# Two attention layers on eight cores: float32r split matmuls against plain float32 matmuls

## The chip, the cores and the metric

The kernel runs on one Trainium2 chip, on 8 cores in two dies of four. Every core computes one image of the batch by itself; nothing is exchanged. The metric is the device time of the slowest core in microseconds. Three runs of the kernel before took 491.0, 491.01 and 492.02 us.

## The reference

x has 8 images of 512 channels by 1024 pixels. There are two layers.

```
layer 0:  xn = group_norm(x, 32 groups) * gn_w + gn_b
          q, k, v = qkv_w @ xn + qkv_b         (8 heads of 64 channels)
          p = softmax(q^T k / sqrt(64))        (1024 x 1024 for each head)
          x = (x + proj_w @ (p v) + proj_b) / sqrt(2)
layer 1:  the same without a norm, output x + proj_w @ (p v) + proj_b
```

## The kernel before

One core holds its image as `acc` (128 partitions, 4 channel chunks, 1024 pixels) in float32. The heads are worked in 4 pairs. A step is one pair and one block of 128 query pixels, so a layer has 32 steps. In each step TensorE makes the scores of the next step for both heads (L345, float32, 64 rows of the array for each head, side by side), VectorE the row maxima (L572), ScalarE the exponentials with their row sums (L455), VectorE the inverse (L577), GpSimd the scaling (L756). VectorE turns 32x32 blocks (L588), and 16 DMAs on SyncE's queue carry a quarter's blocks into `probs_t` (L266). PV (L376, float32, one head on each half of the array's columns) comes once for every two steps. The last quarter of a layer is turned by TensorE instead (L361).

The order of all else is written out by hand in `schedule`: for each step a list of small units, of the kinds `q` and `k` (one pair, one half of the pixels), `v` (two pairs, 256 pixels), `pv` and `proj` (one pair, a quarter of the pixels, half of the output channels). Each small unit takes one of two PSUM banks (`ps_small`) in turn and waits for it in `start_small`. TensorE runs `scores(step + 1)` and then the units of `step`. ScalarE empties q, k, v and pv units, VectorE adds proj units into `acc` (L598). PSUM has three slots for scores, and `scores` waits for the exponential that frees one (L341).

The projections are made of float32r matmuls. Each float32 operand is kept as a rounded part HI and a remainder LO, and three products are summed: HI by HI, HI by LO, LO by HI. So a q or k unit is 12 matmuls of 512 columns (L313), a v unit 24 of 256 columns (L327), a proj unit 6 of 256 columns (L391). The parts come about like this:
- Weights: a DMA of 256 KB into `w_stage` (first four: into `probs_t`), ScalarE rounds (L512), GpSimd subtracts (L766). `WEIGHTS` says in which step. Later loads are issued on ScalarE's queue (L213).
- x: VectorE makes HI (L670 in layer 0, L676 in layer 1); the remainders are made half by GpSimd (L761), half by VectorE (L681).
- PV's result: ScalarE empties the bank twice, into `o_hi` and `o_sum` (L480, L481), GpSimd subtracts (L772), and `o_split` releases the projection.

The prologue loads x, takes statistics for the group norm on VectorE (L619 to L666), with two small matmuls that average over groups (L398, L404) and a power on GpSimd (L777); normalised x is written by ScalarE (`raw`, L508) and by VectorE (L670). Then come the first k unit, the first q unit and the second k unit, and the first scores.

Of the kernel before, what the change touches and what calls it, by code (L numbers as in the profile page):

```python
# [6 lines left out]
F32R = mybir.dt.float32r  # L7
# [4 lines left out]
P = 128  # L12
# [6 lines left out]
HI, LO = 0, 1  # L19
QUAD = 32  # L20

K_ORDER = (0, 2, 1, 3)
# [11 lines left out]
def schedule(layer):  # L34
# [14 lines left out]
    for p in range(PAIRS):  # L49
        for quarter in range(4):  # L50
# [16 lines left out]


WEIGHTS = [("k", 1, 0), ("q", 1, 1), ("v", 2, 3), ("v", 3, 4), ("o", 0, 5), ("k", 2, 6), ("q", 2, 8), ("o", 1, 11),
           ("k", 3, 13), ("o", 2, 18), ("q", 3, 19), ("v", 4, 20), ("v", 5, 21), ("k", 4, 24), ("q", 4, 25), ("o", 3, 27)]  # L70


# [12 lines left out]
def build(nc, x, w, b, gn, pb, y):  # L85
# [9 lines left out]
    with ExitStack() as ctx:  # L95
# [18 lines left out]
        o_sum = sb("o_sum", [P, 2, 256])  # L114
        o_hi = sb("o_hi", [P, 2, 256], F32R)
        ident = sb("ident", [P, P])
        o_lo = sb("o_lo", [P, 2, 256], F32R)
# [33 lines left out]
        o_out = sem("o_out")  # L151
        o_split = sem("o_split")
        act_own = sem("act_own")
        w_first = [sem(f"w_first{n}") for n in range(4)]
        stage_ready = [sem(f"stage_ready{i}") for i in range(2)]
        stage_used = [sem(f"stage_used{i}") for i in range(2)]
        w_hi = sem("w_hi")
        w_ready = {n: sem(f"w_ready_{n}") for n in "qkvo"}
# [9 lines left out]
        x_ready = [sem(f"x_ready{n}") for n in range(2)]  # L168
        x_hi = sem("x_hi")
        x_split = [[sem(f"x_split{half}_{n}") for n in range(2)] for half in range(2)]  # L170
# [10 lines left out]
        FIRST_W = [("k", 0), ("q", 0), ("v", 0), ("v", 1)]  # L181
        raw = blocks[0][:].rearrange("p t c h b i -> p (t c h b i)").rearrange("p (c t) -> p c t", c=KC)

        def hi_count(layer, half, c):

            return (2 * layer + half) * KC + c + 1

        def late(c):

            return c // (KC // 2)  # L190

        def first_w(n):

            return pt[0][:].rearrange("p a c h i -> p (a c h i)")[:, n * BANK:(n + 1) * BANK].rearrange("p (k m) -> p k m", k=KC)

        def w_tile(kind, pair, part):

            if kind == "v":
                return wv[:, part, :, pair % 2 * P:(pair % 2 + 1) * P]
            return wo[pair % 2][:, part] if kind == "o" else wt[kind][:, part]  # L200

        def passes(layer):

            used = [found for found in WEIGHTS if found[1] < PAIRS or layer + 1 < LAYERS]
            return [(len(WEIGHTS) * layer + n, *found) for n, found in enumerate(used)]

        every_pass = [(n, kind, layer * PAIRS + pair) for layer in range(LAYERS) for n, kind, pair, _ in passes(layer)]

        def load_stage(queue, n):

            found = [(kind, g) for m, kind, g in every_pass if m == n]
            for kind, g in found:
                queue.dma_start(stage[n % 2][:].rearrange("p k m -> p (k m)"), w[g, :, KINDS.index(kind), :]).then_inc(stage_ready[n % 2], 16)  # L213
# [30 lines left out]
        def _(sp):  # L244
# [4 lines left out]
            for n, (kind, pair) in enumerate(FIRST_W):  # L249
                sp.dma_start(first_w(n).rearrange("p k m -> p (k m)"), w[pair, :, KINDS.index(kind), :]).then_inc(w_first[n], 16)  # L250
            sp.dma_start(bias[:], b.rearrange("t p j -> p t j")).then_inc(params, 16)
            sp.dma_start(gnw[:], gn[0]).then_inc(params, 16)
            sp.dma_start(gnb[:], gn[1]).then_inc(params, 16)
            sp.dma_start(obias[:], pb.rearrange("l p c -> p l c")).then_inc(params, 16)
            for n in range(2):
                load_stage(sp, n)
# [22 lines left out]
        def _(pe):  # L279
# [14 lines left out]
            def project_qk(layer, key):  # L294

                kind, pair, half = key
                fresh = kind == "k" and pair == 0
                if half == 0:

                    pe.wait_ge(w_ready[kind], 1).then_inc(w_ready[kind], -1)  # L300
                out = start_small(layer, key)
                if fresh:
                    terms = [(wl, HI, k) for k in range(KC) for wl in (HI, LO)] + [(HI, LO, k) for k in K_ORDER]
                else:
                    terms = [(wl, xl, k) for k in K_ORDER for wl, xl in ((HI, HI), (HI, LO), (LO, HI))]
                for n, (wl, xl, k) in enumerate(terms):
                    if fresh and xl == LO:

                        pe.wait_ge(x_split[half][late(k)], 1).then_inc(x_split[half][late(k)], -1)
                    elif fresh and wl == HI:  # L310

                        pe.wait_ge(x_hi, hi_count(layer, half, k))
                    last = nc.tensor.matmul(out[:], wt[kind][:, wl, k, :], xs[:, xl, k, halves[half]], start=n == 0, stop=n == len(terms) - 1)  # L313
                last.then_inc(to_act, 1)

            def project_v(layer, key):

                _, two, n = key
                if n == 0:

                    pe.wait_ge(w_ready["v"], 2).then_inc(w_ready["v"], -2)
                out = start_small(layer, key)
                terms = [(wl, xl, k) for k in K_ORDER for wl, xl in ((HI, HI), (LO, HI), (HI, LO))]
                for i in range(2):
                    pixels = slice((2 * n + i) * P, (2 * n + i + 1) * P)
                    for m, (wl, xl, k) in enumerate(terms):
                        last = nc.tensor.matmul(out[:, i * 256:(i + 1) * 256], xs[:, xl, k, pixels], wv[:, wl, k, :], start=m == 0, stop=m == len(terms) - 1)  # L327
                last.then_inc(to_act, 1)
# [51 lines left out]
            def project_out(layer, key):  # L380

                _, p, quarter, part = key
                if quarter == 0 and part == 0:

                    pe.wait_ge(w_ready["o"], 1).then_inc(w_ready["o"], -1)
# [53 lines left out]
        def _(act):  # L439
# [3 lines left out]
            def own(instruction):  # L443

                instruction.then_inc(act_own, 1)
                act.wait_ge(act_own, 1).then_inc(act_own, -1)

# [26 lines left out]
            def keep_o(layer, key):  # L474
# [5 lines left out]
                nc.scalar.activation(o_hi[:, quarter % 2, :], ps_m[n][:, 0:256], ACT.Identity, bias=bias_at(layer, p, 2))  # L480
                own(nc.scalar.activation(o_sum[:, quarter % 2, :], ps_m[n][:, 0:256], ACT.Identity, bias=bias_at(layer, p, 2)))  # L481
                act.sem_inc(small_free[n], 1)
                act.sem_inc(o_out, 1)

            def keep_turned(layer, u):

                act.wait_ge(to_act, 1).then_inc(to_act, -1)
                nc.scalar.activation(turned_place(u, 0), turned_from(layer, u, 0), ACT.Copy).then_inc(turned_out[0], 1)

            def take(layer, key):  # L490
# [6 lines left out]
                elif key[0] == "turn":  # L497
                    keep_turned(layer, key[1])

            def finish(layer, pixels, c):  # L500
# [3 lines left out]
                                     scale=oscale[:, layer:layer + 1]).then_inc(out_ready if layer + 1 == LAYERS else x_ready[late(c)], 1)  # L504

            def normalise(half, c):

                nc.scalar.activation(raw[:, c, halves[half]], acc[:, c, halves[half]], ACT.Identity, bias=coef_b[:, c:c + 1], scale=coef_a[:, c:c + 1]).then_inc(x_ready[late(c)], 1)  # L508

            def round_w(kind, pair, source):  # L510

                nc.scalar.activation(w_tile(kind, pair, HI), source, ACT.Copy).then_inc(w_hi, 1)  # L512

            def next_stage(n):

                act.wait_ge(stage_used[n % 2], 1).then_inc(stage_used[n % 2], -1)
                load_stage(act, n + 2)

            for n, (kind, pair) in enumerate(FIRST_W):

                act.wait_ge(w_first[n], 16)
                round_w(kind, pair, first_w(n))

            act.wait_ge(coef_ready, 1)
            for half in range(2):
                for c in range(KC):
                    normalise(half, c)
            for key in (FIRST_K, FIRST_Q, SECOND_K):
# [332 lines left out]
```

## Time and profile before

| | |
|---|---|
| median of three runs | 491.01 us |
| profiled execution | 489.56 us, span of its slowest core 487.8 us |
| spans of the cores | 484.5 to 487.8 us |
| mean granted TensorE clock of the cores | 0.990 to 0.996 |
| PEclk line of the page | 9 (90% or more) in 38 of 40 slices, 8 in two of the last four |
| DMA engines' share in the loop | mostly 0.6 to 1.0 |

The span goes from the first to the last instruction of the slowest core. TensorE appears as PE (matmuls) and PEld (weight loads, which overlap matmuls). Ends of matmuls are modelled, so the distance between starts tells more of the pace than the length. In the timeline a row merges neighbouring instructions of one line: start, time from its start to its last end, engine, line, operation, operands, count, and in brackets the idle time before it and what ended it.

### The profile page before, as it was taken

How to read it: one execution, taken by the hardware profiler on the slowest of the kernel's cores; microseconds unless marked ns; L12 is line 12 of the kernel's file. 1: busy time of each engine (PE TensorE's matmuls, PEld its weight loads, DVE VectorE, ACT ScalarE, POOL GpSimd, SP SyncE). 2: the span in 40 equal slices, each digit the busy share in tenths (PEclk: the TensorE clock that was granted, in tenths of full speed). 3: DMA queues.
4: the chain of work that ended last, by engine and by line, in shares of the span. 5: the costliest groups of instructions: out<-in, count | busy, mean ns of one | idle time of the engine just before them, and what ended most of it. 6: DMA issues, size and time to landing. Idle time of an engine off the chain costs nothing. (4 is left out here: it accounts for less than half of the span.)

```text
span 487.8 us, 8504 instructions; the slowest of 8 cores (484.5 to 487.8 us)
## 1 busy us (share of the span) xinstructions
PE 447.2 (92%) x2756; PEld 293.3 (60%) x2756; DVE 372.5 (76%) x496; ACT 252.5 (52%) x437; POOL 221.1 (45%) x211
## 2 busy tenths in 40 slices
PE   0289999999999999987999999999999999988995
PEld 0157766666566656644876766666666666644584
DVE  3684776888888868899565577688888887888842
ACT  1434565555555655645543556555554654444464
POOL 1452545555544654654342445554554553345421
PEclk9999999999999999999999999999999999999898
DMA  8500487997887899888600169799798795777753
GB/s 196 107 1 1 91 187 178 214 199 173 196 208 174 180 191 191 199 204 212 148 1 1 14 134 208 173 210 214 143 222 203 159 206 134 171 176 165 177 151 127
DMA packets 32171, 76.08 MB, mean 156 GB/s; under 512 B 10112, under 2 KB 11136, under 8 KB 32128
## 3 DMA queue, kind: packets, MB, share of 16 engines
q1 hardware_dynamic: 28384, 68.73, 59.3%
q10 hardware_dynamic: 3744, 6.82, 9.2%
q8 instruction: 22, 0.36, 0.3%
q14 instruction: 21, 0.17, 0.1%
HBM read 10.51 MB, written 2.10 MB: 26 GB/s over the span
## 5 line engine op out<-in xcount | busy, mean ns | idle before, releaser
L756 POOL TENSOR_SCALAR probs<-probs,row_inv 128x1024 f32<-128x1024 f32 x120 | 134.8, 1123 | 203.4 <-POOLq L755 102.1
L572 DVE TENSOR_REDUCE neg_max<-ps_scores 128x1 f32<-128x1024 f32 x128 | 154.9, 1212 | 76.7 <-DVEq L571 76.1
L455 ACT ACTIVATE probs<-ps_scores,neg_max 128x1024 f32<-128x1024 f32 x120 | 134.2, 1119 | 135.4 <-ACTq L451 134.6
L588 DVE STREAM_TRANSPOSE probs_blocks<-probs 128x1024 f32<-128x1024 f32 x120 | 146.9, 1224 | 0.0
L345 PE MATMUL ps_scores<-k_heads,q_heads 64*128 64x512 f32 x512 | 129.5, 625 | 10.0 <-ACT probs L455 7.4
L376 PE MATMUL ps_small<-probs_t,v_pixels 128*64 128x256 f32 x1024 | 117.2, 382 | 2.0 <-issue 1.1
L376 PEld LDWEIGHTS ps_small<-probs_t,v_pixels 128*64 128x64 f32 x1024 | 73.1, 137 | 36.8 <-issue 2.7
L345 PEld LDWEIGHTS ps_scores<-k_heads,q_heads 64*128 64x128 f32 x512 | 44.4, 187 | 60.0 <-issue 44.2
L391 PEld LDWEIGHTS ps_small<-o_hi,w_o 128*128 128x128 f32 x256 | 44.1, 191 | 36.4 <-issue 36.1
L391 PE MATMUL ps_small<-o_hi,w_o 128*128 128x256 f32 x256 | 61.6, 305 | 1.1 <-PEq L285 1.1
L313 PE MATMUL ps_small<-xs,w_k 128*128 128x512 f32 x192 | 49.7, 409 | 7.0 <-DVE xs L670 6.1
L598 DVE TENSOR_TENSOR acc<-ps_small,acc 128x512 f32<-128x512 f32 x64 | 42.6, 666 | 13.2 <-DVEq L596 12.7
L327 PEld LDWEIGHTS ps_small<-w_v,xs 128*128 128x128 f32 x384 | 47.0, 191 | 6.2 <-issue 6.1
L327 PE MATMUL ps_small<-w_v,xs 128*128 128x256 f32 x384 | 49.0, 285 | 0.0
L313 PEld LDWEIGHTS ps_small<-xs,w_k 128*128 128x128 f32 x192 | 36.5, 196 | 19.0 <-DVE xs L670 7.4
L313 PE MATMUL ps_small<-xs,w_q 128*128 128x512 f32 x192 | 47.5, 396 | 0.0
L313 PEld LDWEIGHTS ps_small<-xs,w_q 128*128 128x128 f32 x192 | 35.1, 188 | 14.5 <-issue 7.6
L391 PE MATMUL ps_small<-o_lo,w_o 128*128 128x256 f32 x128 | 36.3, 284 | 0.0
L772 POOL TENSOR_TENSOR o_lo<-o_sum,o_hi 128x256 fp32r<-128x256 f32 x32 | 24.0, 749 | 16.3 <-POOLq L771 16.3
L391 PEld LDWEIGHTS ps_small<-o_lo,w_o 128*128 128x128 f32 x128 | 24.5, 192 | 0.2
L455 ACT ACTIVATION_READ_ACCUMULATOR probs<-ps_scores,neg_max 128x1 f32 x120 | 23.1, 192 | 0.0
L480 ACT ACTIVATE o_hi<-ps_small,bias 128x256 fp32r<-128x256 f32 x32 | 15.0, 468 | 12.3 <-ACTq L478 12.3
(64 smaller groups left out, 240.4 us busy)
## 6 DMA issues: line engine op xcount, KB each, us to landing
probs_t<-probs_blocks SPq DMA_DIRECT2D x480, 128.0 KB, 3.4
w_stage<-w ACTq DMA_DIRECT2D x26, 256.0 KB, 5.1
acc<-x SPq DMA_DIRECT2D x8, 256.0 KB, 5.9
probs_t<-w SPq DMA_DIRECT2D x4, 256.0 KB, 9.0
y<-acc SPq DMA_DIRECT2D x4, 256.0 KB, 2.7
y<-acc SPq DMA_DIRECT2D x8, 128.0 KB, 1.9
w_stage<-w SPq DMA_DIRECT2D x2, 256.0 KB, 5.8
bias<-b SPq DMA_DIRECT2D x1, 12.0 KB, 8.0
```

The source lines that it names most:

```text
L313: last = nc.tensor.matmul(out[:], wt[kind][:, wl, k, :], xs[:, xl, k, halves[half]], start=n == 0, stop=n == len(terms) - 1)
L327: last = nc.tensor.matmul(out[:, i * 256:(i + 1) * 256], xs[:, xl, k, pixels], wv[:, wl, k, :], start=m == 0, stop=m == len(terms) - 1)
L345: last = nc.tensor.matmul(ps_s[(first + h) % SLOTS][:, halves[half]], qs[rows, p % 2, qb * P:(qb + 1) * P], ks[rows, p % 2, halves[half]], ...
L376: last = nc.tensor.matmul(out[h * D:(h + 1) * D, 0:256], vst[:, p, c, h * D:(h + 1) * D], pt[quarter % 2][:, :, c, h, :].rearrange("p a (b ...
L391: last = nc.tensor.matmul(out[:, i * 256:(i + 1) * 256], wo[p % 2][:, wl, 2 * part + i, :], o[:, quarter % 2, :], start=n == 0, stop=n == 2)
L455: nc.scalar.activation(probs_of(layer, u), ps_s[n % SLOTS][:], ACT.Exp, bias=neg_max[:, u % 2:u % 2 + 1], accum_out=row_sum[:, u % 2:u % 2 ...
L480: nc.scalar.activation(o_hi[:, quarter % 2, :], ps_m[n][:, 0:256], ACT.Identity, bias=bias_at(layer, p, 2))
L572: nc.vector.tensor_reduce(neg_max[:, u % 2:u % 2 + 1], ps_s[(2 * layer * STEPS + u) % SLOTS][:], AX_X, ALU.max, negate=True).then_inc(max_ ...
L588: done = nc.vector.transpose(blocks[g % 3][:, :, :, u % 2, u // 2 % 2, :].rearrange("p t c i -> p c t i"), probs_of(layer, u).rearrange("p ...
L598: add = nc.vector.tensor_tensor(at, ps_m[n][:].rearrange("p (c q) -> p c q", c=2), at, ALU.add)
L756: nc.gpsimd.tensor_scalar(probs_of(layer, u), probs_of(layer, u), row_inv[:, u % 8:u % 8 + 1], 1.0, ALU.mult, ALU.mult).then_inc(probs_rea ...
L772: nc.gpsimd.tensor_tensor(o_lo[:, quarter % 2, :], o_sum[:, quarter % 2, :], o_hi[:, quarter % 2, :].bitcast(F32), ALU.subtract).then_inc( ...
```

## The change

The q, k, v and output projections become plain float32 matmuls of `xs`, `wt`, `wv`, `wo` and `o_out`: 4 in a q or k unit (512 columns), 8 in a v unit and 2 in a proj unit (256 columns). All HI and LO parts, their instructions and semaphores are gone. Weights go by DMA right into their places: two buffers each for q, k and v, four for o; twelve loads are issued at the start on SyncE's queue, the others on ScalarE's queue when the last reader of the buffer is done (`next_weights`). In the prologue VectorE takes the deviation from PSUM and copies the mean later, bias scaling comes after the normalisations, VectorE normalises chunks 0 and 2 and ScalarE chunks 1 and 3, straight into `xs`, and the four small parameter loads move from SyncE's queue to ScalarE's.

```diff
-        xs = sb("xs", [P, 2, KC, T], F32R)
+        xs = sb("xs", [P, KC, T])
-        wt = {n: sb(f"w_{n}", [P, 2, KC, P], F32R) for n in "qk"}
-        wv = sb("w_v", [P, 2, KC, 2 * P], F32R)
-        wo = [sb(f"w_o{i}", [P, 2, KC, P], F32R) for i in range(2)]
-        stage = [sb(f"w_stage{i}", [P, KC, P]) for i in range(2)]
+        wt = {n: [sb(f"w_{n}{i}", [P, KC, P]) for i in range(2)] for n in "qk"}
+        wv = [sb(f"w_v{i}", [P, KC, 2 * P]) for i in range(2)]
+        wo = [sb(f"w_o{i}", [P, KC, P]) for i in range(PAIRS)]
...
+            for kind, g in (("k", 0), ("q", 0), ("v", 0), ("v", 1), ("k", 1), ("q", 1), ("v", 2), ("v", 3), ("o", 0), ("o", 1), ("o", 2), ("o", 3)):
+                load(sp, kind, g)
... project_qk
-                for n, (wl, xl, k) in enumerate(terms):
-                    last = nc.tensor.matmul(out[:], wt[kind][:, wl, k, :], xs[:, xl, k, halves[half]], start=n == 0, stop=n == len(terms) - 1)
+                for k in range(KC):
+                    if kind == "k" and pair == 0:
+                        engine, count = x_made(layer, k)
+                        pe.wait_ge(xs_ready[half][engine], count)
+                    last = nc.tensor.matmul(out[:], wt[kind][pair % 2][:, k, :], xs[:, k, halves[half]], start=k == 0, stop=k == KC - 1)
... project_v
+                    for k in range(KC):
+                        last = nc.tensor.matmul(out[:, i * 256:(i + 1) * 256], xs[:, k, pixels], wv[two][:, k, :], start=k == 0, stop=k == KC - 1)
... project_out
-                    pe.wait_ge(o_split, 1).then_inc(o_split, -1)
+                    emptied(layer, ("pv", p, quarter))
-                    for n, (wl, o) in enumerate(((HI, o_hi), (HI, o_lo), (LO, o_hi))):
-                        last = nc.tensor.matmul(out[:, i * 256:(i + 1) * 256], wo[p % 2][:, wl, 2 * part + i, :], o[:, quarter % 2, :], start=n == 0, stop=n == 2)
+                    last = nc.tensor.matmul(out[:, i * 256:(i + 1) * 256], wo[p][:, 2 * part + i, :], o_out[:, quarter % 2, :], start=True, stop=True)
... scalar engine
-                nc.scalar.activation(o_hi[:, quarter % 2, :], ps_m[n][:, 0:256], ACT.Identity, bias=bias_at(layer, p, 2))
-                own(nc.scalar.activation(o_sum[:, quarter % 2, :], ps_m[n][:, 0:256], ACT.Identity, bias=bias_at(layer, p, 2)))
+                nc.scalar.activation(o_out[:, quarter % 2, :], ps_m[n][:, 0:256], ACT.Identity, bias=bias_at(layer, p, 2)).then_inc(small_free[n], 1)
+            def next_weights(layer, key):
+                g = layer * PAIRS
+                if key[0] in "qk" and key[2] == 1:
+                    used = [(key[0], g + key[1] + 2)]
+                elif key[0] == "v" and key[2] == 3:
+                    used = [("v", g + 2 * key[1] + 4), ("v", g + 2 * key[1] + 5)]
+                elif key[0] == "pv" and key[1] > 0 and key[2] == 2:
+                    used = [("o", g + key[1] - 1 + PAIRS)]
+                elif key == FIRST_K and layer > 0:
+                    used = [("o", g + PAIRS - 1)]
...
+            act.wait_ge(acc_ready[0], 32)
+            act.dma_start(gnw[:], gn[0]).then_inc(params, 16)
...
+                for c in range(1, KC, 2):
+                    normalise(half, c)
+            act.wait_ge(biases_ready, 1)
... vector engine
+                nc.vector.tensor_tensor(cvar[:], moments[:, :, 0], ps_m[bank[0, ("norm", "mean")]][:, 0:2 * KC].rearrange("p (c s) -> p c s", s=2)[:, :, 0],
+                                        ALU.subtract).then_inc(dve_own, 1)
+            for half in range(2):
+                for c in range(0, KC, 2):
+                    normalise(half, c)
             own(nc.vector.tensor_scalar(bias[:, :, 0], bias[:, :, 0], SCALE, None, ALU.mult))
...
+                        keep_x(0, c)
... gpsimd: rest_x, rest_w, rest_o and their calls removed
```

## Rows read from the trace of the kernel before

**Rows 1.** The page, part 1: each engine's busy us, share of the span, instructions.
```profile
PE 447.2 (92%) x2756; PEld 293.3 (60%) x2756; DVE 372.5 (76%) x496; ACT 252.5 (52%) x437; POOL 221.1 (45%) x211
```

**Rows 2.** The page's groups: shapes, count, busy us, mean ns, idle us before, releaser.
```profile
L345 PE MATMUL ps_scores<-k_heads,q_heads 64*128 64x512 f32 x512 | 129.5, 625 | 10.0 <-ACT probs L455 7.4
L376 PE MATMUL ps_small<-probs_t,v_pixels 128*64 128x256 f32 x1024 | 117.2, 382 | 2.0 <-issue 1.1
...
L313 PE MATMUL ps_small<-xs,w_k 128*128 128x512 f32 x192 | 49.7, 409 | 7.0 <-DVE xs L670 6.1
```

**Rows 3.** Timeline, TensorE, from the first scores of layer 1.
```profile
263.10 1.99 PE L345 MATMUL ps_scores<-k_heads,q_heads 64*128 64x512 f32 x8 [0.86 <-ACT k_heads L463]
...
265.01 3.01 PE L313 MATMUL ps_small<-xs,w_q 128*128 128x512 f32 x12
...
267.87 3.03 PE L327 MATMUL ps_small<-w_v,xs 128*128 128x256 f32 x24
...
270.83 1.99 PE L345 MATMUL ps_scores<-k_heads,q_heads 64*128 64x512 f32 x8
```

**Rows 4.** Timeline, TensorE's weight loads within two steps' scores.
```profile
123.83 0.19 PEld L345 LDWEIGHTS ps_scores<-k_heads,q_heads 64*128 64x128 f32 x2 [0.24 <-issue]
...
124.25 0.19 PEld L345 LDWEIGHTS ps_scores<-k_heads,q_heads 64*128 64x128 f32 x2 [0.24 <-issue]
...
263.63 0.19 PEld L345 LDWEIGHTS ps_scores<-k_heads,q_heads 64*128 64x128 f32 x2 [0.23 <-issue]
264.06 0.19 PEld L345 LDWEIGHTS ps_scores<-k_heads,q_heads 64*128 64x128 f32 x2 [0.23 <-issue]
```

**Rows 5.** Timeline: a projection and the unit behind it, PV units, transposes.
```profile
119.64 0.39 PE L391 MATMUL ps_small<-o_hi,w_o 128*128 128x256 f32 x1
...
120.45 2.91 PE L313 MATMUL ps_small<-xs,w_k 128*128 128x512 f32 x12
...
126.11 3.67 PE L376 MATMUL ps_small<-probs_t,v_pixels 128*64 128x256 f32 x32
...
238.41 1.91 PE L361 MATMUL ps_scores<-ident,probs_blocks 128*128 128x128 f32 x16
...
242.17 7.13 PE L376 MATMUL ps_small<-probs_t,v_pixels 128*64 128x256 f32 x64 [0.42 <-PEq L285]
```

**Rows 6.** Timeline of the prologue.
```profile
14.71 0.16 DVE L636 COPY gmean<-ps_small 128x4 f32<-128x4 f32 x1 [1.01 <-DVEq L634]
...
18.63 1.14 DVE L662 TENSOR_TENSOR coef_a<-rstd,gnw 128x4 f32<-128x4 f32 x1 [1.57 <-POOL rstd L777]
...
20.23 1.16 DVE L666 TENSOR_TENSOR coef_b<-gnb,coef_b 128x4 f32<-128x4 f32 x1
21.31 0.16 DVE L701 TENSOR_SCALAR bias<-bias 128x8 f32<-128x8 f32 x1
...
22.00 3.86 DVE L670 TENSOR_SCALAR xs<-acc,coef_a,coef_b 128x512 fp32r<-128x512 f32 x4 [0.15 <-DVEq L567]
...
22.60 3.11 PE L313 MATMUL ps_small<-xs,w_k 128*128 128x512 f32 x6 [5.85 <-DVE xs L670]
...
25.91 2.60 PE L313 MATMUL ps_small<-xs,w_k 128*128 128x512 f32 x6 [0.20 <-DVE xs L670]
...
28.35 2.91 PE L313 MATMUL ps_small<-xs,w_q 128*128 128x512 f32 x12
...
34.39 0.47 PE L313 MATMUL ps_small<-xs,w_k 128*128 128x512 f32 x1 [0.63 <-PEq L309]
...
35.72 1.99 PE L345 MATMUL ps_scores<-k_heads,q_heads 64*128 64x512 f32 x8 [0.86 <-ACT k_heads L463]
```

**Rows 7.** Timeline: scores behind a step without PV, late in layer 0.
```profile
209.96 1.99 PE L345 MATMUL ps_scores<-k_heads,q_heads 64*128 64x512 f32 x8 [1.85 <-ACT probs L455]
```

**Rows 8.** Timeline: ScalarE and GpSimd behind the last PV unit.
```profile
479.24 0.47 ACT L481 ACTIVATE o_sum<-ps_small,bias 128x256 f32<-128x256 f32 x1
...
480.06 0.74 POOL L772 TENSOR_TENSOR o_lo<-o_sum,o_hi 128x256 fp32r<-128x256 f32 x1 [2.73 <-POOLq L771]
```

More of the change, by code:

```diff
@@ L6 @@
 F32 = mybir.dt.float32
-F32R = mybir.dt.float32r
 ALU = mybir.AluOpType
@@ L150, in build @@
         to_dve = sem("to_dve")
[L151 to L158, printed above, removed]
+        w_loaded = {n: [sem(f"w_loaded_{n}{i}") for i in range(PAIRS if n == "o" else 2)] for n in "qkvo"}
         acc_ready = [sem(f"acc_ready{c}") for c in range(KC)]
@@ L167, in build @@
         coef_ready = sem("coef_ready")
-        x_ready = [sem(f"x_ready{n}") for n in range(2)]
-        x_hi = sem("x_hi")
-        x_split = [[sem(f"x_split{half}_{n}") for n in range(2)] for half in range(2)]
+        biases_ready = sem("biases_ready")
+        x_ready = sem("x_ready")
+        xs_ready = [[sem(f"xs_ready{half}_{name}") for name in ("dve", "act")] for half in range(2)]
         params = sem("params")
@@ L180, in build, with load, x_made @@
         OUTPUT = [halves[0], slice(3 * 256, T), slice(HALF, 3 * 256)]
[L181 to L213, printed above, removed]
+        def load(queue, kind, g):
+            if kind == "o":
+                place, landed_at = wo[g % PAIRS][:], w_loaded["o"][g % PAIRS]
+            elif kind == "v":
+                place, landed_at = wv[g // 2 % 2][:, :, g % 2 * P:(g % 2 + 1) * P], w_loaded["v"][g // 2 % 2]
+            else:
+                place, landed_at = wt[kind][g % 2][:], w_loaded[kind][g % 2]
+            queue.dma_start(place, w[g, :, KINDS.index(kind), :].rearrange("p (k m) -> p k m", k=KC)).then_inc(landed_at, 16)
+        def x_made(layer, c):
+            return (0, KC // 2 + c + 1) if layer else (c % 2, c // 2 + 1)
         def landings(g):
@@ L319, in project_v @@
                 if n == 0:
-                    pe.wait_ge(w_ready["v"], 2).then_inc(w_ready["v"], -2)
+                    pe.wait_ge(w_loaded["v"][two], 32 * (layer + 1))
                 out = start_small(layer, key)
-                terms = [(wl, xl, k) for k in K_ORDER for wl, xl in ((HI, HI), (LO, HI), (HI, LO))]
                 for i in range(2):
                     pixels = slice((2 * n + i) * P, (2 * n + i + 1) * P)
-                    for m, (wl, xl, k) in enumerate(terms):
-                        last = nc.tensor.matmul(out[:, i * 256:(i + 1) * 256], xs[:, xl, k, pixels], wv[:, wl, k, :], start=m == 0, stop=m == len(terms) - 1)
+                    for k in range(KC):
+                        last = nc.tensor.matmul(out[:, i * 256:(i + 1) * 256], xs[:, k, pixels], wv[two][:, k, :], start=k == 0, stop=k == KC - 1)
                 last.then_inc(to_act, 1)
@@ L498, in take @@
                     keep_turned(layer, key[1])
+                next_weights(layer, key)
             def finish(layer, pixels, c):
@@ L539, in _ @@
                         take(layer, key)
-                    for n, kind, pair, at in passes(layer):
-                        if at + 1 == step:
-                            next_stage(n)
-                    for n, kind, pair, at in passes(layer):
-                        if at == step:
-                            act.wait_ge(stage_ready[n % 2], 16).then_inc(stage_ready[n % 2], -16)
-                            round_w(kind, pair, stage[n % 2][:])
                     before = steps[layer][step]
@@ L696, in _ @@
             channel_variance()
+            keep_group_mean()
             group_variance()
@@ L734, in _ @@
                     for c in range(KC):
-                        split_hi(0, c)
-                    for c in range(KC // 2, KC):
-                        rest_x(layer + 1, 0, c, acc)
+                        keep_x(0, c)
                 for key in END_C:
@@ L741, in _ @@
                     for c in range(KC):
-                        split_hi(1, c)
-                    for c in range(KC // 2, KC):
-                        rest_x(layer + 1, 1, c, acc)
+                        keep_x(1, c)
         @block.gpsimd
```

127 lines of the change are left out of this document (25 added, 102 removed).

## The prediction

> **What bounds the kernel now.** I read the engines' shares first [rows 1]: TensorE is busy 447.2 of 487.8 us, VectorE 372.5, the others less. A busy share of a queue of matmuls can be padding, so I went on to the groups [rows 2] and to the waits: in the whole execution TensorE stands idle 10.0 us ahead of the scores (L345), the one place in the loop with idle time worth naming; the 22.6 us before its first projection [rows 6] is most of the rest. Then I read the timeline of one stretch start to start [rows 3], because a unit's cost to the queue is the distance from its start to the next unit's start, not its length. There q (L313) follows the scores at once, v (L327) follows q, scores follow v. TensorE's queue is the bound of nearly every step, and what a unit of q, k, v or of the output projection costs there is what this change is worth. Everything the change takes off ScalarE and GpSimd (o_sum, the roundings, the subtractions) lies beside that queue and is priced at nothing, as long as TensorE stays the longest.
>
> **What one float32 matmul costs.** The page counts 512 matmul records for L345 and 1024 for L376 [rows 2], and the program issues 256 and 512: a float32 matmul is two passes. Weight loads of the scores start at 263.63 and 264.06, and at 123.83 and 124.25 [rows 4]: 0.43 and 0.42 us for one pass of 512 columns; I use 0.425. The first pass takes 0.53 (263.10 to 263.63), so 0.10 is what a change of array shape costs, before and after alike; four passes with one such change on either side make 1.90, and 1.91 is measured (263.10 to 265.01) [rows 3]. For 256 columns one PV unit is 7.13 - 3.67 = 3.46 us for 16 passes, 0.216 each [rows 5]; half of 0.425 is 0.2125, and I use that.
>
> There is a doubt here, and it is the largest of the forecast. In both of these lines two matmuls run side by side, on half of the array's rows or columns each, while the new matmuls use all 128 by 128 alone. The only float32 work of that shape in the loop is the transposes: sixteen of 128 columns within 1.91 us [rows 5], at most 0.12 each, and a float32r matmul of 256 columns takes that long for twice the columns. So a single full-size float32 pass also streams at half the float32r rate. Bounds for a 512-column pass: 0.23, the pace of a float32r one [rows 3], and 0.53, the pace with a weight load in the open [rows 4]. I take 0.425: same columns, same type, and nearer to the transposes.
>
> **The sum over the loop.**
> - q and k: a unit is 12 float32r matmuls today, 265.01 to 267.87 = 2.86 us with 0.10 of the shape change in it: 2.76 [rows 3]. It becomes 4 matmuls of 2 passes, 8 x 0.425 = 3.40. There are 32 units; the 3 of the prologue are counted apart: 29 x 0.64 = +18.6.
> - v: 24 matmuls of 256 columns, 267.87 to 270.83 = 2.96, less 0.10 for the change to the scores: 2.86. It becomes 16 passes, 3.40. 16 x 0.54 = +8.6.
> - output projection: 6 matmuls, 119.64 to 120.45 = 0.81, less 0.10: 0.71 [rows 5]. It becomes 4 passes, 0.85. 64 units, 8 of them at the layers' ends counted apart: 56 x 0.14 = +7.8. In the short steps without PV late in a layer, the scores wait for the exponential anyhow (idle 1.85 us before 209.96) [rows 7]; there are two such waits in each layer, and each swallows its projection: 4 x 0.14 = -0.6.
>
> Weights now come straight into float32 tiles, two buffers for q, k and v, four for o. The same 32 transfers of 256 KB run, 20 instead of 26 of them issued by ScalarE, and the layer-1 ones go out as soon as the last reader is done, many steps early; I price them at 0. If one were late, the unit that reads it would stand still for about its landing time, some 5 us, once. Their cover is those steps. POOL's queue now holds only the scaling of probabilities; the scores of the next step don't wait for POOL, so nothing comes back on the path.
>
> Waits that are added: ScalarE's q, k takes wait for `biases_ready` once, behind two 128x4-sized VectorE instructions and four normalisations; that is over before the first k unit ends. The `emptied` wait in place of o_split asks for one ScalarE copy instead of two and a POOL subtraction; queued behind it is only TensorE's own stream.
>
> **The layers' ends.** Behind the last two PV units the projection's second bank is freed after two ScalarE copies; the second (o_sum) takes 0.47 us, then the subtraction 0.74 [rows 8]. Without them the second projection starts about 0.4 us earlier, and then the units go at VectorE's pace of adding, as before. Twice -0.4 = -0.8. The copies of x into xs and the low halves at the layer's boundary lie beside two PV units of 7.13 us [rows 5] and are late for nobody before or after.
>
> **The prologue.** The first projection starts at 22.60 [rows 6]. Off the chain go: the copy of the group mean (0.16 and its hand-over, 0.40 together), the slow form of two 128x4 instructions on VectorE, 1.14 and 1.16 instead of the 0.16 that the same size takes elsewhere, which ran while POOL subtracted weights (-2.0), and the two bias instructions between 21.31 and the first normalisation at 22.00 (-0.6); one hand-over is added (+0.2): 22.60 - 0.4 - 2.0 - 0.6 + 0.2 = 19.8. But TensorE starts at half pace: six float32r matmuls take 2.60 us at 25.91 where, from 28.35, twelve take 2.91, which is 1.2 against 2.4 GHz (the page's clock line shows no dip there). The rise came between these two rows, by my estimate some 5.2 us after the first matmul, and I assume the same again. Then three of the new matmuls run at 1.70 each (5.1), nine at 0.85 (7.6), the last pass starts at 32.1, ends 0.6 later (mean 0.625) [rows 2], and the copy of k and the hand-overs take 0.86 as today: scores at 33.6 to 33.8 instead of 35.72: -2.0. Were it cold throughout, +6 instead. The parameters' four small transfers move to ScalarE's queue at about 5 us, and are waited for at 18.2; x and 3 MB of weights share the engines with them. Priced at 0, up to +3 if they queue.
>
> **Sum:** 18.6 + 8.6 + 7.8 - 0.6 - 0.8 - 2.0 = +31.6 us. The profiled execution took 489.6, so 521.2; the median of the runs is 491.0, 1.4 above it, so 522.6.
>
> A rule to weigh: the Trainium skill, FP8 and Floating Point Precision, TensorE Precision Notes, says that true float32 takes four passes through the array. By that, with each pass at the pace of a float32r one, a projection goes from three passes to four, and the sum would be that of the third rival below; the trace counts two records per matmul, each longer, which comes out cheaper.
>
> **Rivals.**
> 1. *Hidden in the waits* (0.08). The longer units eat all 10.0 us of idle time ahead of the scores [rows 2] instead of 0.6: 522.6 - 9.4 = 513. For it: that idle time exists. Against it: it sits mostly in steps with one or two small projections, where only 0.14 each can go in, and the big units stand where TensorE never waits.
> 2. *A lone full-size float32 pass isn't slower than a float32r one* (0.04), the pace of L345 and L376 being that of two matmuls that share the array. Then q, k: 8 x 0.23 = 1.84, -0.92 x 29; v: 16 x 0.119 = 1.90, -0.96 x 16; projection 0.47, -0.24 x 56: -55.5, and -3.4 from the ends, waits and prologue. VectorE takes part of it back, busy 372.5 us [rows 1]; I leave two thirds: -39, 452. It decides below 0.36 us for a 512-column pass: the three sums hold 29 x 8 + 16 x 8 + 56 x 2 = 472 such passes, against 80.0 + 45.8 + 39.8 us of matmuls today and the 3.4. Against it: the transposes [rows 5].
> 3. *Four passes at full pace each* (0.05): q, k 16 x 0.23 = 3.68, +0.92 x 29; v 32 x 0.119 = 3.81, +0.95 x 16; projection 0.94, +0.23 x 56: +55, less 3.4: 542.
> 4. *Weight loads in the open* (0.03): every pass pays the 0.10. q, k +1.44 x 29, v +2.14 x 16, projection +0.54 x 56, less 3.4: +103, 594. Against it: in the loads of the scores the second and third pass don't pay it [rows 4].
> 5. *The change does no harm* (0.02): VectorE, busy 372.5 of the some 450 us of the two layers' loops, is the real bound and TensorE's starts only follow it; then +0, 491. Against it: scores start within 0.10 us of the end of the unit before them wherever a big unit stands in the step [rows 3].
>
> The forecast has 0.78. Its own spread is some 7 us each way (pitch 0.415 to 0.435: 4.7 either way; prologue -1 to +6; the queue of parameters). The range goes from 513 to 532. About 0.2% (1 us) is what a measurement here can tell. Faster holds rival 2 and a little of rival 5: 0.04; same 0.01; slower 0.95.
>
> **What would show it.** Right: L313 with 128 records for k and for q, starts 0.42 to 0.43 apart; units of q or k some 3.4 us start to start; first projection near 20 us; first scores near 34; idle time before L345 still close to 10 us; TensorE's share above 92%. Wrong: passes at 0.21 to 0.23 (rival 2), four records per matmul (rival 3), gaps of 0.1 ahead of each pass (rival 4), L345's idle near 0 with units of 3.4 us (rival 1), or a first projection later than 22.

## The result and the profile after

The changed kernel takes 525.0 us, the median of four runs (523.66 to 526.7), against 491.0 for the kernel before on the same chip. The ratio is 1.0706, 95% interval 1.0672 to 1.0741: slower by 34 us. The forecast was 522.6, range 513 to 532. The profiled execution took 523.66 us with a span of 521.9, against 489.56 and 487.8. In some of the runs below the cores of a die ran at a lower granted clock; all comparisons and medians of this document leave those runs out.

The page of the changed kernel, part 1 (busy us, share, instructions), part 2's clock line, and part 5 (groups: count, busy us, mean ns, idle us before, releaser):

```profile
PE 488.6 (94%) x2372; PEld 266.6 (51%) x2372; DVE 353.9 (68%) x484; ACT 217.5 (42%) x369; POOL 145.8 (28%) x139
...
PEclk9999999999999999998999999999999999998899
...
L289 PE MATMUL ps_scores<-k_heads,q_heads 64*128 64x512 f32 x512 | 130.8, 630 | 8.9 <-ACT probs L392 7.1
...
L333 PE MATMUL ps_small<-o_out,w_o 128*128 128x256 f32 x256 | 71.0, 404 | 0.4 <-PEq L240 0.3
...
L259 PE MATMUL ps_small<-xs,w_k 128*128 128x512 f32 x128 | 59.7, 613 | 3.8 <-DVE xs L608 3.5
L259 PE MATMUL ps_small<-xs,w_q 128*128 128x512 f32 x128 | 58.6, 600 | 0.0
L271 PE MATMUL ps_small<-w_v,xs 128*128 128x256 f32 x256 | 58.4, 382 | 0.0
```

Against [rows 1], TensorE is busy 41.4 us more, though it has 384 matmul records fewer; GpSimd is busy 75.3 us less, ScalarE 35.0, VectorE 18.6, and the loop got slower all the same. Idle time ahead of the scores (L289) is 8.9 where it was 10.0 [rows 2]. The 128 records each for k and q are 64 matmuls of two passes.

The timeline of the changed kernel at the start of layer 1, TensorE alone (start us, length, line, operation, count, idle before):

```profile
271.80 3.60 PE L259 MATMUL ps_small<-xs,w_q 128*128 128x512 f32 x8
275.23 3.60 PE L259 MATMUL ps_small<-xs,w_k 128*128 128x512 f32 x8
279.69 1.99 PE L289 MATMUL ps_scores<-k_heads,q_heads 64*128 64x512 f32 x8 [0.87 <-ACT k_heads L400]
```

and in the first steps of layer 0:

```profile
34.84 3.70 PE L259 MATMUL ps_small<-xs,w_q 128*128 128x512 f32 x8
38.37 3.62 PE L271 MATMUL ps_small<-w_v,xs 128*128 128x256 f32 x16
41.92 1.99 PE L289 MATMUL ps_scores<-k_heads,q_heads 64*128 64x512 f32 x8
```

A q unit followed by a k unit takes 275.23 - 271.80 = 3.43 us, 0.429 for each of its eight passes. A v unit takes 41.92 - 38.37 = 3.55 with one change of array shape in it, so 3.45. In [rows 3] these were 2.86 and 2.96, with 0.10 of shape change in each. A q unit followed by a k unit stands in the trace of the kernel before as well:

```profile
256.63 2.88 PE L313 MATMUL ps_small<-xs,w_q 128*128 128x512 f32 x12
259.35 2.88 PE L313 MATMUL ps_small<-xs,w_k 128*128 128x512 f32 x12
```

That is 259.35 - 256.63 = 2.72, so the change costs 0.71 us for such a unit.

To see where the 34.1 us of span went, I summed, over the whole trace, the distance from each TensorE matmul's start to the next one's start, by the line of the first (waits behind a unit are in its line's sum):

| us | before | after | difference | mean difference, all 8 cores |
|---|---|---|---|---|
| until the first projection | 22.6 | 19.6 | -3.0 | -2.2 |
| q and k | 96.5 | 116.8 | +20.2 | +20.8 |
| v | 48.0 | 57.4 | +9.3 | +9.3 |
| output projection | 68.7 | 74.6 | +5.9 | +5.8 |
| scores | 125.0 | 126.4 | +1.3 | -0.8 |
| PV, transposes | 121.8 | 122.1 | +0.4 | +0.4 |

The first three columns are of the slowest core of each profile, the last one is the mean over all eight cores of the same two executions. The differences, made before rounding, add up to 34.1 on the slowest core and to 33.4 in the mean. The prologue, from the changed kernel's timeline:

```profile
17.95 0.16 DVE L599 TENSOR_TENSOR coef_a<-rstd,gnw 128x4 f32<-128x4 f32 x1 [1.57 <-POOL rstd L687]
...
18.57 0.16 DVE L603 TENSOR_TENSOR coef_b<-gnb,coef_b 128x4 f32<-128x4 f32 x1
...
18.97 1.92 DVE L608 TENSOR_SCALAR xs<-acc,coef_a,coef_b 128x512 f32<-128x512 f32 x4 [0.24 <-DVEq L503]
...
19.57 5.61 PE L259 MATMUL ps_small<-xs,w_k 128*128 128x512 f32 x8 [3.50 <-DVE xs L608]
...
25.02 3.60 PE L259 MATMUL ps_small<-xs,w_q 128*128 128x512 f32 x8
...
32.92 1.99 PE L289 MATMUL ps_scores<-k_heads,q_heads 64*128 64x512 f32 x8 [0.87 <-ACT k_heads L400]
```

Each of the two coefficient instructions that took 1.14 and 1.16 in [rows 6] takes 0.16. The first k unit has eight passes within 5.61 us where the q unit behind it has eight within 3.60: the first matmuls go at half the later pace, the lower of the clock's two levels (1.2 and 2.4 GHz), as before. The row of the granted clock doesn't record this stretch, it says 1.00 from 19 to 25 us. Scores start at 32.92 instead of 35.72.

The slowest core is not typical here. On core 4 of the same execution the first k unit starts at 20.13, the next unit at 26.70, 6.57 us later against 5.45, and the scores start at 34.59:

```profile
20.13 6.73 PE L259 MATMUL ps_small<-xs,w_k 128*128 128x512 f32 x8 [3.51 <-DVE xs L608]
```

Over the eight cores the first scores start at 34.99 to 35.99 before (mean 35.4) and at 32.92 to 34.97 after (mean 34.1). So the prologue is 1.3 us shorter in the mean, not 2.8.

### The profile page after: what moved, and what is told of

Its sections match the earlier page's. It is cut to its first block and busy times, and to the rows that moved or that the text cites. A ratio compares the mean times of both kernels' runs of the same rounds, so it can differ in the third digit from the quotient of the medians.

```text
span 521.9 us, 7195 instructions; the slowest of 8 cores (517.8 to 521.9 us)
## 1 busy us (share of the span) xinstructions
PE 488.6 (94%) x2372; PEld 266.6 (51%) x2372; DVE 353.9 (68%) x484; ACT 217.5 (42%) x369; POOL 145.8 (28%) x139
## 5 line engine op out<-in xcount | busy, mean ns | idle before, releaser
L289 PE MATMUL ps_scores<-k_heads,q_heads 64*128 64x512 f32 x512 | 130.8, 630 | 8.9 <-ACT probs L392 7.1
L289 PEld LDWEIGHTS ps_scores<-k_heads,q_heads 64*128 64x128 f32 x512 | 44.8, 188 | 69.9 <-issue 55.4
L333 PE MATMUL ps_small<-o_out,w_o 128*128 128x256 f32 x256 | 71.0, 404 | 0.4 <-PEq L240 0.3
L333 PEld LDWEIGHTS ps_small<-o_out,w_o 128*128 128x128 f32 x256 | 45.1, 193 | 43.3 <-issue 39.3
L259 PE MATMUL ps_small<-xs,w_k 128*128 128x512 f32 x128 | 59.7, 613 | 3.8 <-DVE xs L608 3.5
L259 PE MATMUL ps_small<-xs,w_q 128*128 128x512 f32 x128 | 58.6, 600 | 0.0
L259 PEld LDWEIGHTS ps_small<-xs,w_k 128*128 128x128 f32 x128 | 24.6, 196 | 33.6 <-issue 29.2
L259 PEld LDWEIGHTS ps_small<-xs,w_q 128*128 128x128 f32 x128 | 23.5, 190 | 32.6 <-issue 32.5
L400 ACT ACTIVATE k_heads<-ps_small,bias 128x512 f32<-128x512 f32 x16 | 11.0, 689 | 28.8 <-ACTq L399 28.8
L513 DVE RECIPROCAL row_inv<-row_sum 128x1 f32<-128x1 f32 x128 | 19.0, 149 | 3.1 <-ACT probs_blocks L392 2.6
L400 ACT ACTIVATE q_heads<-ps_small,bias 128x512 f32<-128x512 f32 x16 | 11.0, 690 | 23.2 <-ACTq L399 23.2
L417 ACT ACTIVATE o_out<-ps_small,bias 128x256 f32<-128x256 f32 x32 | 15.0, 470 | 12.4 <-ACTq L415 12.4
```

The costliest lines, as they stand in the source:

```text
L259: last = nc.tensor.matmul(out[:], wt[kind][pair % 2][:, k, :], xs[:, k, halves[half]], start=k == 0, stop=k == KC - 1)
L289: last = nc.tensor.matmul(ps_s[(first + h) % SLOTS][:, halves[half]], qs[rows, p % 2, qb * P:(qb + 1) * P], ks[rows, p % 2, halves[half]], ...
L333: last = nc.tensor.matmul(out[:, i * 256:(i + 1) * 256], wo[p][:, 2 * part + i, :], o_out[:, quarter % 2, :], start=True, stop=True)
L400: nc.scalar.activation((qs if kind == "q" else ks)[:, pair % 2, halves[half]], ps_m[n][:], ACT.Identity, bias=bias_at(layer, pair, "qk".in ...
L513: nc.vector.reciprocal(row_inv[:, u % 8:u % 8 + 1], row_sum[:, u % 2:u % 2 + 1]).then_inc(inv_ready, 1)
```

## The experiments

Theory: the change costs what it adds to TensorE's queue, unit by unit, and what it takes off the other engines is worth nothing once the prologue is over. Rivals: part of the cost comes from the new loads and waits; or projections stand in waits and cost less; or VectorE is the bound.

**All projections back to three float32r matmuls, in the changed kernel.**

```diff
+            nc.scalar.activation(wr[:], wv[0][:], ACT.Copy).then_inc(wr_ready, 1)
...
-                    last = nc.tensor.matmul(out[:], wt[kind][pair % 2][:, k, :], xs[:, k, halves[half]], start=k == 0, stop=k == KC - 1)
+                    for n in range(3):
+                        last = nc.tensor.matmul(out[:], wr[:, k, 0:P], xs[:, k, halves[half]], start=k == 0 and n == 0, stop=k == KC - 1 and n == 2)
```

The v and output projection are edited alike. `wr` and what feeds the matmuls (`xs`, `o_out`) are float32r. All units read the same rounded weights and no remainders are made, so this kernel, like the four behind it that use `wr`, doesn't compute the layers' result; it shows their time alone.

> The changed kernel with every projection matmul turned back into three float32r matmuls, as many as the split kernel has, but without the split: all units read one set of weights, rounded once by ScalarE in the prologue (1.1 us beside the statistics), and the remainders are left out. The weight transfers and every wait stay. My theory, that the change costs what TensorE's queue gets longer and that the work taken off ScalarE, GpSimd and VectorE is worth nothing in the loop: q and k 32 x (3.43 - 2.76) = -21.4, v 16 x (3.46 - 2.86) = -9.6, output projection 56 x 0.15 = -8.4, so 525.0 - 39 = 486 us, which is below the kernel before by the prologue and a little more (489 to 484). Rival, that part of the 34 us comes from the new loads and waits and not from the matmuls: 490 or more. Rival, that the lighter preparation also speeds up the loop: below 482.

Measured: 488.3 us, ratio to the kernel before 0.995 (0.991 to 0.999), its profiled execution 487.66. That is 36.7 below the changed kernel, within the theory's span. So the loads, buffers and waits of the new structure together cost nothing that can be told from zero (the interval is 2 us each way), and the loss is in the kind of matmul. No remainders are made in this kernel, GpSimd is busy 146.4 us instead of 221.1, and still the loop is no faster: over the eight cores of the profiles the first scores start 3.8 us earlier than in the kernel before (mean 31.6 against 35.4), and from there to the end it takes 450.6 us against 450.7. The preparation of the split had been free in the loop.

**One kind of unit at a time.** The same edit for q and k alone, for v alone, for the output projection alone.

> The changed kernel, with the q and k units alone made of three float32r matmuls for each float32 one (one rounded set of weights for all units, no remainders); v and output projection stay float32. By the matmul theory 32 x 0.67 = 21.4 us less than 525.0: 503.6. If the waits around a unit set its price, less than half of it: above 514.

> The changed kernel, with the v units alone made of three float32r matmuls for each float32 one (one rounded set of weights, no remainders). By the matmul theory 16 x 0.60 = 9.6 us less than 525.0: 515.4. If v units stand where TensorE waits anyhow: 523 or more.

> The same kernel as the one with float32r v units alone, for more runs. By the matmul theory 515.4, with 525.0 for the changed kernel; by the rival 523 or more.

> The changed kernel, with the output projection alone made of three float32r matmuls for each float32 one (one rounded set of weights, no remainders). By the matmul theory 56 x 0.15 = 8.4 us less, minus 0.6 for the projections that fill a wait: 517.2. If most projections stand in steps where the scores wait for the exponential: 522 or more.

| float32r again | expected us | runs | difference to 525.0 | ratio to before (95%) |
|---|---|---|---|---|
| q and k | 503.6 | 501.7, 501.6 | -23.4 | 1.024 (1.018 to 1.030) |
| v | 515.4 | 514.8 to 516.7, median 515.5; 515.8 in the first try | -9.5 | 1.052 (1.048 to 1.055) |
| output projection | 517.2 | 517.9 to 520.4, median 519.3 | -5.7 | 1.061 (1.056 to 1.066) |

The kernel before, measured beside these runs, took 490.1 to 491.0 us. The parts sum to 38.6; together they gave 36.7, and each is known to some 2 to 3 us, so the two agree. The first row rests on two runs; its 2.0 us above the expected 21.4 are within the interval. So q and k are three fifths of the loss. For the output projection the theory says 7.8 and 5.7 was measured. The two are not far apart against an uncertainty of some 2.5 us, but the trace shows a place for the difference. The group of the scores in the kernel with float32r output projection:

```profile
L292 PE MATMUL ps_scores<-k_heads,q_heads 64*128 64x512 f32 x512 | 129.8, 626 | 10.4 <-ACT probs L397 7.8
```

TensorE waits 10.4 us ahead of the scores there and 8.9 in the changed kernel: 1.5 us of the longer projections lay in waits, instead of the 0.6 that I had given them. The clock is a second place: the cores' mean granted clock is 0.987 to 0.994 in this kernel's profile against 0.990 to 0.999 in the changed kernel's, and the scores' sum of starts, in the mean of the cores, 125.9 us against 123.5. The two were not told apart.

**One float32r matmul for each float32 one.** How far is TensorE the bound? Against the kernel with three, here for q and k; v and output projection are edited alike:

```diff
-                    for n in range(3):
+                    for n in range(1):
```

> The changed kernel with every projection matmul turned into one float32r matmul (one rounded set of weights, no remainders): TensorE's projections shrink to a quarter or so. By TensorE's queue alone 525 - 29 x 2.5 - 16 x 2.5 - 56 x 0.6 = 378 us. If VectorE and the chain of scores, maximum and exponential take over, as in the short steps before (11.2 us for two steps, 64 steps = 358, with some 65 us of prologue, layer ends and tail): 415 to 440. This tells how far TensorE is the bound, and what comes next.

Measured: 438.0 to 442.3, ratio 0.891 (0.885 to 0.897), median 439.3, at the upper end of the expected. By the estimate above, TensorE's queue alone would get 147 us shorter (525 to 378), and the kernel gains 86. From this kernel's page, part 5:

```profile
L294 PE MATMUL ps_scores<-k_heads,q_heads 64*128 64x512 f32 x512 | 143.7, 685 | 52.3 <-ACT probs L399 38.8
```

The scores now wait 52.3 us, mostly for exponentials: in part of the steps the chain of scores, maximum and exponential has become the bound. TensorE and VectorE are each busy 80% of the span. And something else took time. Its timeline, TensorE alone:

```profile
151.19 1.25 PE L263 MATMUL ps_small<-xs,w_rounded 128*128 128x512 f32 x4 [1.94 <-PEq L243]
152.38 3.53 PE L294 MATMUL ps_scores<-k_heads,q_heads 64*128 64x512 f32 x8
```

and the stretches of 2 us around it (from:to and length, TensorE's busy us and count, granted clock, DMA share, GB/s):

```profile
148.00:150.00 2.00, 1.26 (x6) 1.00 1.03 236
150.00:152.00 2.00, 0.81 (x4) 1.00 1.01 232
152.00:154.00 2.00, 2.00 (x6) 0.53 1.06 235
154.00:156.00 2.00, 2.00 (x7) 0.62 1.01 188
```

The eight records of the scores take 3.53 us instead of the 1.99 of [rows 3]. The granted clock is 0.53 there: the array fell to its lower level, 1.2 GHz, behind two stretches of 2 us in which it was busy 1.26 and 0.81 us. The busy time of the scores is 143.7 us against 130.8 in the changed kernel. In the profiles of the kernels before and after, whose TensorE rests less, the mean granted clock is 0.990 to 0.999; here it is 0.946 to 0.975. So TensorE, once it waits more, gives back some of the gain; how much was not measured apart.

**Only the shorter prologue, with the split kept.** The kernel before, edited in the prologue alone:

```diff
-            group_mean()
             deviation()
             deviation_squared()
             channel_variance()
+            keep_group_mean()
...
+            pool.wait_ge(w_hi, 1).then_inc(w_hi, -1)
+            pool.wait_ge(calm, 1)
+            first_k_rest(0)
             inverse_root()
-            for n, (kind, pair) in enumerate(FIRST_W[:2]):
-                rest_w(kind, pair, first_w(n))
+            pool.wait_ge(coef_ready, 1)
+            first_k_rest(1)
```

> The kernel before, with float32r split as it was, and only the prologue shortened: the deviation read from PSUM, GpSimd's subtraction for the first k weights in two halves put beside TensorE's variance matmul and behind the coefficients, so that VectorE's small instructions don't meet it, the bias instructions behind the first half of x, the subtractions for v weights behind VectorE's last one for x. Theory, that the start moves by what leaves the chain (about 2.7 us) and that the late end of VectorE's last subtraction (34.2 us, beside GpSimd's v weights) costs another 0.8: 491.0 - 3.5 = 487.5 us. Rival, that the first k unit then waits for its halves (GpSimd and VectorE as loaded as before) and all is given back: 490.5 or more.

Measured: ratio 0.9962 (0.9934 to 0.9990), about 1.9 us faster (0.5 to 3.2); expected were 3.5. In its profiled execution the first projection starts at 20.13 (22.60 before) and the first scores at 34.00 (35.72). The second part of the theory failed: I had put GpSimd's subtraction for v behind a semaphore that VectorE raises after its last subtraction, but it rose while the last two subtractions (30.16 to 32.53) were still to be done, so GpSimd started at 30.47 and lay beside VectorE again. VectorE and GpSimd of this kernel:

```profile
26.37 3.87 DVE L680 TENSOR_SCALAR xs<-acc,coef_a,coef_b 128x512 fp32r<-128x512 f32 x4 [0.24 <-DVEq L574]
27.00 2.96 POOL L774 TENSOR_TENSOR xs<-probs_blocks,xs 128x512 fp32r<-128x512 f32 x2 [2.48 <-POOLq L816]
...
30.16 2.37 DVE L691 TENSOR_TENSOR xs<-probs_blocks,xs 128x512 fp32r<-128x512 f32 x2
30.47 1.50 POOL L779 TENSOR_TENSOR w_v<-probs_t,w_v 128x512 fp32r<-128x512 f32 x1 [0.52 <-issue]
```

Four roundings of x take 3.87 us beside GpSimd. In the changed kernel four took 1.92 (its prologue, above), but with float32 output. The kernel with all projections as three float32r matmuls has the float32r output and a resting GpSimd:

```profile
19.01 1.92 DVE L617 TENSOR_SCALAR xs<-acc,coef_a,coef_b 128x512 fp32r<-128x512 f32 x4 [0.24 <-DVEq L512]
```

1.92 again: the type costs nothing, the neighbour doubles the time. The kernel before shows how. Its first coefficient instruction runs from 18.63 to 19.77, the last from 20.23 to 21.39 [rows 6], and GpSimd's subtractions beside them:

```profile
18.49 1.26 POOL L766 TENSOR_TENSOR w_k<-probs_t,w_k 128x512 fp32r<-128x512 f32 x1
20.11 1.26 POOL L766 TENSOR_TENSOR w_q<-probs_t,w_q 128x512 fp32r<-128x512 f32 x1 [0.35 <-POOLq L765]
```

They end at 19.75 and 21.37: each time VectorE's small instruction ends 0.02 us behind the GpSimd instruction that had started before it. That led to the last kernel.

**All remainders of x in layer 0 by VectorE.** The shortened kernel above, with this and with GpSimd's subtraction for the first q weights put behind VectorE's two bias instructions. The edit against the kernel before:

```diff
-                for c in range(KC // 2, KC):
-                    dve.wait_ge(x_ready[1], 1).then_inc(x_ready[1], -1)
+                for c in K_ORDER:
+                    dve.wait_ge(x_ready[late(c)], c % 2 + 1 + 2 * half)
                     rest_x(0, half, c, raw)
...
-            for half in range(2):
-                for c in range(KC // 2):
-                    pool.wait_ge(x_ready[0], 1).then_inc(x_ready[0], -1)
-                    rest_x(0, half, c, raw)
```

> The kernel before, split as it was, with the prologue shortened as in the first try and in addition all remainders of x in layer 0 made by VectorE instead of half by GpSimd. Reason: VectorE took 0.96 to 1.07 us for a normalisation of 512 columns beside GpSimd and 0.48 in the changed kernel with GpSimd at rest. Theory, that GpSimd's instructions hold VectorE up: eight roundings at 0.5 and eight subtractions at 0.65 end near 28 us instead of 32.5, TensorE runs without a gap from the first k unit on and the first scores start at 31.8 to 32.3 instead of 34.0: 1.9 us below the first try, 3.8 below the kernel before (ratio 0.992). Rival, that the float32r output and not GpSimd makes these instructions long: VectorE with twice the subtractions ends later than 32.5 and the time is that of the first try or worse (ratio 0.996 or more).

Measured: 486.3 us (485.64 to 488.18), ratio 0.9923 (0.9899 to 0.9948). Its timeline:

```profile
18.57 2.36 DVE L680 TENSOR_SCALAR xs<-acc,coef_a,coef_b 128x512 fp32r<-128x512 f32 x4 [0.24 <-DVEq L574]
...
20.85 2.48 DVE L691 TENSOR_TENSOR xs<-probs_blocks,xs 128x512 fp32r<-128x512 f32 x4
...
25.91 2.98 PE L319 MATMUL ps_small<-xs,w_q 128*128 128x512 f32 x12 [0.80 <-PEq L288]
27.05 2.49 DVE L691 TENSOR_TENSOR xs<-probs_blocks,xs 128x512 fp32r<-128x512 f32 x4
27.67 3.02 POOL L782 TENSOR_TENSOR w_v<-probs_t,w_v 128x512 fp32r<-128x512 f32 x1 [2.19 <-POOLq L781]
...
31.04 1.27 POOL L782 TENSOR_TENSOR w_v<-probs_t,w_v 128x512 fp32r<-128x512 f32 x1 [0.35 <-POOLq L781]
...
32.47 1.99 PE L351 MATMUL ps_scores<-k_heads,q_heads 64*128 64x512 f32 x8 [0.86 <-ACT k_heads L469]
```

VectorE does twice the subtractions and is done at 29.5 instead of 32.5. So the rival, that float32r output makes these instructions long, is out, and GpSimd's half of the work moved onto VectorE made VectorE finish earlier. The time is the expected one, the way there not quite: VectorE was to be done near 28, and TensorE was to run without a gap, but it stands idle 0.80 us before the q unit at 25.91, so the scores start at 32.47 and not by 32.3. This row also shows the other side: GpSimd's first subtraction for v starts at 27.67, among VectorE's four subtractions, which keep their length (2.49), and now GpSimd is held up: 3.02 us against 1.27 for its next one, with its end 1.15 us behind VectorE's. In these three instances the instruction that had started first kept its length, and the other one, VectorE's or GpSimd's, ended late. GpSimd should have waited for VectorE's last subtraction here too, and again the semaphore came before it.

This version is the fastest with the split kept: 0.8% below the kernel before (its interval excludes equality) and some 7% below the changed one. Against the shortened kernel the step is not shown by the times, as the two intervals overlap (0.9934 to 0.9990 and 0.9899 to 0.9948); over the eight cores of the profiles the first scores start at 34.2 and 33.0 in the mean.

## Why the prediction was right, point by point

The forecast was +31.6 us in the profiled execution; +34.1 came. Its steps:

- **What bounds the kernel.** Right. Restoring the matmuls alone gave everything back; the other engines' work gave nothing, to within 2 us.
- **The doubt: the pace of a lone full-size float32 pass.** Right side, size a little low: 0.429 instead of 0.425 for 512 columns, 0.216 instead of 0.2125 for 256. The transposes' row [rows 5] had been the right witness; rival 2 (a pace of 0.23) is out. Rivals 3 and 4 are out as well: two records per matmul, and no 0.10 ahead of each. The Trainium skill (FP8 and Floating Point Precision, TensorE Precision Notes) says that true float32 takes four passes through the array. With each at the pace of a float32r matmul, 0.23 us [rows 3], a unit would have taken some 3.7 us, an estimate. The trace has two records for each matmul and 3.43 us for a unit, 7% less. One record of 512 columns takes 0.429 us, 1.9 times a float32r one (2.72 / 12 = 0.227), so whether a record is one passage through the array or two, the trace doesn't show; "pass" here means a record.
- **q and k, +18.6.** Too low. By the sums of starts 20.0 for the 29 units (20.2 less 0.2 that the three of the prologue took longer), 0.69 each, and 19.9 in all in the mean of the cores: a unit takes 3.43, and one that follows another of its kind took 2.72 before, not 2.76. The experiment gave 23.4 for all 32 units.
- **v, +8.6.** 3.45 or 3.46 instead of 3.40: +9.3 by the sums of starts, 9.5 by the experiment. Together with q and k this is 2.1 us too little, most of it from the pass that was set too short.
- **Output projection, +7.8 - 0.6.** Too high: +5.9 by the sums, the layers' ends included, 5.7 by the experiment. The part that lies in waits was set too small: the idle time ahead of the scores fell by 1.1 us from before to after, and by 1.5 between the experiment and the changed kernel, against 0.6. With 1.1 for the waits and 0.2 for the ends (below) the term would be 7.8 - 1.1 - 0.2 = 6.5; the 0.6 us down to 5.9 stay open.
- **The layers' ends, -0.8.** Missed. The last projections, from 512.69 to the last addition at 517.38, take 4.69 us; before, 478.60 to 483.33, 4.73. The bank is freed earlier, as foreseen, but VectorE's last additions come 1.13 to 1.15 us apart in both kernels, and the longer units use up the rest. At the layer's boundary, from the first of these projections to the first k unit, it is 268.29 - 263.93 = 4.36 against 4.58: -0.2 there and nothing at the end.
- **The prologue, -2.0.** -2.8 on the slowest core, -1.3 in the mean of the eight. So 0.8 too small by the one and 0.7 too large by the other: that it came out near is partly luck of the core. The first projection came at 19.57 where 19.8 was forecast (in the mean at 20.1, against 22.3 before). The array rose to its upper level sooner than I assumed, between the weight loads at 23.15 (0.34 us) and 23.74 (0.19 us), so two and a half of the new matmuls ran cold and not three. On core 4 all eight weight loads of the first unit took the longer time (0.33 us, the last at 25.41). The forecast took the time of this rise as fixed, and it differs by some 2 us from core to core. The parameters' transfers on ScalarE's queue made nobody wait.
- **Rival 1, hidden in the waits.** As a whole, no: idle time ahead of the scores went from 10.0 to 8.9 only. In small, it is part of what the output projection shows.
- **Rival 5, VectorE as the bound.** No; with one float32r matmul in place of each float32 one the kernel falls by 86 us, so there was that much room under TensorE.
- **Not in the sum at all:** +1.3 on the scores and +0.4 on PV and transposes. The first is the clock of that one core. Its granted clock was at the lower level in three short places of the loop, around 236, 472 and 486 us, and in two in the kernel before, around 439 and 453. The first of them, with the columns as above:

```profile
236.00:238.00 2.00, 2.00 (x7) 0.50 0.91 209
```

On four of the other cores of the same execution the granted clock never fell in the loop, and the scores took 122.7 us; the least of any core before is 123.3. In the mean of the eight cores the scores took 0.8 us less than before, not 1.3 more.

Against the forecast of 31.6 the terms are off by +1.4 (q, k), +0.7 (v), -0.5 (output projection and ends), -0.8 (prologue) and +1.7 (not foreseen), 2.5 together. So the mechanism stands, and errors of both signs cancelled in part. In the mean of the cores, +33.4, they are +1.3, +0.7, -0.6, +0.7 and -0.4, and the forecast is 1.8 too low.

## What to carry to other kernels

When one engine's queue has no gaps, price a change by what it adds to that queue, start to start, and price work taken off the others at nothing; here 129 us of busy time left ScalarE, GpSimd and VectorE and the kernel got 34 us slower. One float32 matmul costs more than three float32r ones of the same size (3.43 against 2.72 us for four chunks of 512 columns), so here the split pays, because its preparation has idle engines to run on. Look in the prologue for VectorE and GpSimd instructions that are long only beside each other; giving all to VectorE can be faster than sharing. Check a term of a microsecond or two on all cores: here the slowest core's prologue and its clock were each 1.5 to 2 us off the mean.

## What the runs showed of the hardware

- A float32 matmul that uses the full array alone streams at the same pace as two that share it: 0.429 us a pass of 512 columns against 0.42 to 0.43 for the scores.
- A 128x4 instruction of VectorE takes 0.16 us, and 1.14 when a GpSimd subtraction of 128x512 has started before it: it ends 0.02 us behind that one. A GpSimd subtraction of 128x512 that started among VectorE's took 3.02 us instead of 1.27. Four roundings of 128x512 take 1.92 us with GpSimd at rest, 3.85 to 4.29 beside it; writing float32r instead of float32 changes nothing.
- In the kernel with one float32r matmul for each float32 one the granted clock was 0.53 from 152 to 154 us, behind two stretches of 2 us with TensorE busy 1.26 and 0.81 us, and the scores there took 3.53 instead of 1.99 us.
- A semaphore raised by a separate instruction of VectorE's queue came before the instructions ahead of it had ended: GpSimd, which waited for it, started at 30.47 where VectorE's last subtraction ended at 32.53, and in the last kernel at 27.67 where it ended at 29.54.
